# Far counts in 76 blocks, two owners' edges per product, and half of the gated sums on ScalarE and TensorE

## What was changed

1. **Hot blocks.** 76 blocks in place of 88. Ranks 6 to 35 of each segment are taken whole. The first 6 ranks, in which keys that are not far are set to zero, go into `rest` with the last ones; `rest` grows from 640 to 832 columns, and the best 104 of it are taken (13 rounds of `top` in place of 9).
2. **Two owners in one product.** The one-hot weights of an even and an odd owner stand side by side (128 columns), the moving side has the values of both (144 columns): 24 products (L811) per bank in place of 48. The even owner's sums are read on partitions 0 to 63, the odd one's on 64 to 127; the other halves are not read. `take_bank` has four reductions in place of two and writes both halves of `agg`; the DMA and `odd_moved` are gone. Three banks are used instead of four, so the `marks` of the next part go to other banks and wait for both `take_bank`s (before: for the first). The layout of `hot` is [chunk, edge, owner], so `hots_of` repeats each edge's number along the innermost dimension.
3. **Half of the combination.** Blocks 2, 3, 6, 7, 8 and 9 are scaled by ScalarE (`scale_block`, 16 activations), summed over the experts by TensorE with an identity as weights (`block_sum`, 4 fp32 products of 512 columns), and added to x by one VectorE operation (`add_sum`). VectorE combines the other six.
4. **Kept tiles.** VectorE has 10; for 6, ScalarE scales, TensorE sums four experts and x in PSUM, ScalarE copies the sum to `xs`. POOL has no part in it. Stores are of 128 KB.

```diff
-FULL_FAR, REST_FAR, FARCOLS = 36, 72, 88 * FB
+SKIP_FAR, FULL_FAR, REST_FAR, FARCOLS = 6, 36, 104, 76 * FB
...
-        hot = [take([CHUNKS, OWN, BATCH], bf16) for _ in range(2)]
+        hot = [take([CHUNKS, BATCH, OWN], bf16) for _ in range(2)]
...
+        SUMMED = (2, 3, 6, 7, 8, 9)
...
             def mark(g):
 
                 if g:
-                    pe.wait_ge(s["agg_out"], 2 * g - 1)
+                    pe.wait_ge(s["agg_out"], 2 * g)
...
+            def block_sum(b):
+
+                pe.wait_ge(s["scaled"], SUMMED.index(b) + 1)
+                some(pe, s["combined"], b - 1, None)
+                of = eo_back[SLOT_OF[b]]
+                for e in range(EXPERTS):
+                    last = nc.tensor.matmul(block_bank[b % 2], ident[:, :], of[:, :, e * D:(e + 1) * D],
+                                            start=(e == 0), stop=(e == EXPERTS - 1))
+                last.then_inc(s["block_in_psum"], 1)
...
-                    for b in range(BATCH):
-                        at = b % 4 * 3 * ROW
+                    for t in range(BATCH // 2):
+                        at = t % PER_BANK * 2 * 3 * ROW
                         for c in range(CHUNKS):
-                            last = nc.tensor.matmul(sums[k % 2][0:OWN, b // 4, at:at + 3 * ROW], hot[k % 2][:, c, :, b],
-                                                    parts[k % 2][:, c, b, :, :].rearrange("p s v -> p (s v)"),
+                            last = nc.tensor.matmul(sums[k % 2][:, t // PER_BANK, at:at + 2 * 3 * ROW],
+                                                    hot[k % 2][:, c, 2 * t:2 * t + 2, :].rearrange("p u n -> p (u n)"),
+                                                    parts[k % 2][:, c, 2 * t:2 * t + 2, :, :].rearrange("p u s v -> p (u s v)"),
                                                     start=(c == 0), stop=(c == CHUNKS - 1))
...
+            def scale_block(b):
+
+                act.wait_ge(s["gates_ready"], b // PART_BLOCKS + 1)
+                act.wait_ge(eo_loaded[SLOT_OF[b]], 16 * turns(b))
+                for u in range(BLOCK_TILES):
+                    for e in range(EXPERTS):
+                        of = eo_back[SLOT_OF[b]][:, u, e * D:(e + 1) * D]
+                        last = nc.scalar.activation(of, of, ACT.Identity, scale=gates[:, b * BLOCK_TILES + u, e:e + 1])
+                last.then_inc(s["scaled"], 1)
...
-                act.wait_ge(s["agg_out"], 2 * g + 2)
-                act.dma_start(agg[g % 2][OWN:P, :, :], odd[g % 2][:, :, :]).then_inc(odd_moved[g], 16)
                 if g + 1 < PARTS:
                     mark(g + 1)
...
-                                           dloT[:, c * P + BATCH * k:c * P + BATCH * (k + 1)].unsqueeze(1).to_broadcast([P, OWN, BATCH]),
+                                           dloT[:, c * P + BATCH * k:c * P + BATCH * (k + 1)].unsqueeze(2).to_broadcast([P, BATCH, OWN]),
                                            iota_batch, ALU.is_equal)
...
+            def add_sum(b):
+
+                dve.wait_ge(s["block_in_psum"], SUMMED.index(b) + 1)
+                to = xs[:, b * BLOCK_TILES:(b + 1) * BLOCK_TILES, :]
+                V.tensor_tensor(to, to, block_bank[b % 2].rearrange("p (t d) -> p t d", t=BLOCK_TILES), ALU.add).then_inc(s["combined"], 1)
...
                 if g == PARTS - 1:
-                    combine(before.pop(0))
-                    combine(before.pop(0))
+                    for b in (block_of(g - 1, 3), block_of(g, 0), block_of(g, 1)):
+                        add_sum(b)
```

More of the change, by code:

```diff
@@ L960, in _ @@
                                          rows[:, g, :, :, k * HEADS:(k + 1) * HEADS].rearrange("p c o h -> p c h o"), ACT.Identity).then_inc(s["by_head_ready"], 1)
+            mark(0)
+            for g in range(PARTS):
+                if g == PARTS - 1:
+                    for b in (block_of(g - 1, 3), block_of(g, 0), block_of(g, 1)):
+                        scale_block(b)
+                by_heads(g)
+                if g == 2:
+                    scale_block(block_of(g - 1, 3))
                 act.wait_ge(s["exp_in"], g + 1)
@@ L986, in _, with keep_sum @@
                 last.then_inc(s["gated"], 1)
+            def keep_sum(n):
+                act.wait_ge(s["others_in_psum"], n + 1)
+                nc.scalar.activation(xs[:, others[n][1], :], others_bank[n], ACT.Identity).then_inc(s["others_combined"], 1)
+            gate(0)
+            gate(1)
+            for n in range(2, len(others)):
+                gate(n)
+                keep_sum(n - 2)
+            keep_sum(len(others) - 2)
+            keep_sum(len(others) - 1)
         @block.vector
@@ L1590, in combine @@
                 last.then_inc(s["combined"], 1)
+                gated_n[0] += (EXPERTS - 1) * BLOCK_TILES
             for g in range(PARTS):
-                before = [PART_BLOCKS * (g - 1) + b for b in range(PART_BLOCKS)] if g else []
                 hots_of(2 * g)
@@ L1604, in _, with combine_kept @@
                 lowest(2 * g + 1)
-                for b in before[:len(before) // 2]:
-                    combine(b)
+                if g == 2:
+                    add_sum(block_of(g - 1, 3))
+                if g:
+                    combine(block_of(g, 0 if g < PARTS - 1 else 2))
                 take_bank(2 * g)
                 take_bank(2 * g + 1)
-                for b in before[len(before) // 2:]:
-                    combine(b)
+                if g:
+                    combine(block_of(g, 1 if g < PARTS - 1 else 3))
                 merge(g)
                 gating(g)
-            for b in range(KEPT_BLOCKS):
-                combine(BLOCKS + b)
+                if g in (1, 2):
+                    add_sum(block_of(g, 2))
+            def combine_kept(first, n):
+                base = gated_n[0] + (EXPERTS - 1) * first
+                for e in range(EXPERTS):
+                    for u in range(n):
+                        row = xs[:, TILES - PAIR * KEPT + first + u, :]
+                        if e:
+                            dve.wait_ge(s["comb_chain"], base + (e - 1) * n + u + 1)
+                        last = V.scalar_tensor_tensor(row, eo_kept[:, first + u, e * D:(e + 1) * D],
+                                                      gates[:, TILES - PAIR * KEPT + first + u, e:e + 1], row, ALU.mult, ALU.add)
+                        if e < EXPERTS - 1:
+                            last.then_inc(s["comb_chain"], 1)
+                        elif u % PAIR:
+                            last.then_inc(s["combined"], 1)
+            combine_kept(0, 4)
+            combine_kept(4, 4)
+            combine_kept(8, KEPT_TILES - 8)
 _INS = ["x", "adj", "L0_gnn_epsilon", "L0_gnn_W1", "L0_gnn_b1", "L0_gnn_rms_weight", "L0_gnn_W2", "L0_gnn_b2",
```

119 lines of the change are left out of this document (66 added, 53 removed).

## The program it belongs to

```python
x = x + gnn(layernorm(x), adj)            # x: 32 x 256 x 128, adj: 32 x 256 x 256
# ffn on layernorm(x), M = 8192 nodes in its edge list of 524288 edges plus one self loop per node:
h = (x_flat @ W_gat).reshape(M, HEADS, NUM_EXPERTS)       # 4 heads, 4 experts
e = leaky_relu(a_src[src] + a_dst[dst])                   # one score per edge and head
alpha = softmax of e over the edges that share dst
agg = segment_sum(h[src] * alpha, dst) + b_gat            # 16 numbers per node
scores = layernorm(agg, ln_gamma, ln_beta).mean over heads
w = softmax(top 2 of 4 scores)                            # gates, zero for the other two experts
for ei in range(4):
    out += gate[ei] * (gelu(x @ We1[ei] + be1[ei]) @ We2[ei] + be2[ei])
x = x + out
```

## Baseline

| | us |
|---|---|
| median of 3 runs | 1136.98 (1136.52 to 1142.64) |
| profiled execution, its own time | 1138.47 |
| its span | 1136.7 |
| VectorE busy | 904.1 (80%) |
| TensorE busy | 801.8 (71%), mean granted clock 0.768 |
| GpSimd busy | 609.0 (54%) |
| ScalarE busy | 436.9 (38%) |

### Its profile

How to read it: one execution, slowest core, us unless ns; L and a number is a source line. 1 busy time by engine, 2 the same in 40 slices (tenths; PEclk the granted TensorE clock), 3 DMA queues, 4 the chain that set the end, 5 groups by cost and what they waited for, 6 DMA issues and landing times. The chain is left out here.

```text
span 1136.7 us, 17715 instructions
## 1 busy us (share of the span) xinstructions
PE 801.8 (71%) x5180; PEld 684.2 (60%) x5180; DVE 904.1 (80%) x3070; ACT 436.9 (38%) x1069; POOL 609.0 (54%) x553
## 2 busy tenths in 40 slices
PE   0003999999999969969999999999995505040130
PEld 0003778878888858848888888888883404040130
DVE  7998899867888859996999303888887488889877
ACT  1008899965555526525555553000001213021203
POOL 2000000027777750377777777888887778787004
PEclk9999788879999969979999998555555555555555
DMA  8000111122222102212222200000000113425001
GB/s 253 4 0 14 38 45 44 33 54 50 49 56 57 18 8 43 78 47 66 84 65 84 83 10 8 7 7 7 7 7 10 43 16 102 139 66 174 19 23 37
DMA packets 73043, 55.45 MB, mean 49 GB/s; under 512 B 32534, under 2 KB 65689, under 8 KB 72988
## 3 DMA queue, kind: packets, MB, share of 16 engines
q1 hardware_dynamic: 56140, 48.72, 13.5%
q0 software_dynamic: 16384, 5.54, 5.4%
q10 hardware_dynamic: 464, 0.59, 0.2%
HBM read 36.65 MB, written 17.76 MB: 48 GB/s over the span
## 5 line engine op out<-in xcount | busy, mean ns | idle before, releaser
L555 POOL DMA_INDIRECT sb_arena<-table,sb_arena x384 | 460.8, 1200 | 169.8 <-issue 116.7
L539 POOL DMA_INDIRECT sb_late<-lists,sb_window_at x128 | 128.1, 1001 | 282.4 <-DMA lists<-sb_arena 240.7
L1314 DVE TENSOR_TENSOR sb_late<-sb_far_lo,sb_iota_lo 128x1792 bf16<-128x1792 bf16 x88 | 96.1, 1092 | 84.0 <-PE ps_four L730 79.5
L730 PE MATMUL ps_four<-sb_late 128*128 128x64 bf16 x1232 | 159.2, 301 | 4.2 <-DVE sb_late L1316 0.3
L730 PEld LDWEIGHTS ps_four<-sb_late 128*128 128x128 bf16 x1232 | 141.8, 143 | 21.4 <-DVE sb_late L1316 18.1
L703 PE MATMUL ps_four<-sb_we,sb_arena 128*128 128x128 f32 x1024 | 131.9, 282 | 0.0
L703 PEld LDWEIGHTS ps_four<-sb_we,sb_arena 128*128 128x128 f32 x1024 | 119.7, 192 | 14.7 <-issue 14.7
L695 PE MATMUL ps_H<-sb_x2nT,sb_we 128*128 (+1 forms) x512 | 124.7, 388 | 0.0
L896 ACT ACTIVATE sb_arena<-ps_H,sb_be_c 128x256 f32<-128x256 f32 x256 | 107.1, 470 | 30.7 <-PE ps_H L695 28.9
L695 PEld LDWEIGHTS ps_H<-sb_x2nT,sb_we 128*128 128x128 f32 x512 | 95.2, 196 | 11.0
L821 ACT ACTIVATE sb_arena<-sb_arena,sb_owner_mid 128x368 f32<-128x368 f32 x128 | 76.9, 601 | 52.7 <-DVE sb_arena L1057 49.8
(11 more groups left out here) (247 smaller groups left out, 1416.9 us busy)
## 6 DMA issues: line engine op xcount, KB each, us to landing
outputs<-sb_arena SPq DMA_DIRECT2D x24, 512.0 KB, 2.6
sb_arena<-outputs SPq DMA_DIRECT2D x12, 1024.0 KB, 6.3
sb_arena<-in_adj SPq DMA_DIRECT2D x32, 256.0 KB
sb_arena<-table,sb_arena POOLq DMA_INDIRECT x384, 2.8
sb_x2nT<-in_L_ffn_edge_index SPq DMA_DIRECT2D x8, 512.0 KB, 7.6
sb_xs<-in_x SPq DMA_DIRECT2D x32, 128.0 KB, 2.2
out_x<-sb_xs SPq DMA_DIRECT2D x16, 256.0 KB, 2.6
sb_late<-lists,sb_window_at POOLq DMA_INDIRECT x128
```

The source lines that it names most:

```text
L539: pool.indirect_dma_start(bk.bitcast(i32)[:, p * WINDOW:(p + 1) * WINDOW], None, lists, bass.IndirectOffsetOnAxis(ap=window_at[:, p:p + 1] ...
L555: pool.indirect_dma_start(rows[:, g, c, o, :], None, table[0:M, :], bass.IndirectOffsetOnAxis(ap=idxT[:, at:at + 1], axis=0), bounds_check ...
L730: last = nc.tensor.matmul(ps_F, hot_lo[k][:, :, c], hot_hi[k][:, :, c], start=(first and c == 0), stop=(end and c == FB - 1))
L1314: V.tensor_tensor(hot_lo[k], far_lo[:, bass.ds(b * FB, FB)].unsqueeze(1).to_broadcast([P, P, FB]), iota_lo[:, :, :], ALU.is_equal)
```

## A guess before measuring

TensorE bounds the hot blocks, VectorE's order the parts, with gathers as part 3's second condition. Gates at 1088.9, kept tiles 12.6 and storing 7.5 gave span 1109.0, 27.7 less; forecast 1109.3 us, range 1098 to 1121.

## Timing with the edit

The kernel now needs 3.1% less time.

The changed kernel took 1101.14 us in the median of 4 runs (1100.29 to 1107.98), the kernel before 1137.19 in 4 runs beside them: a ratio of 0.969, with an interval of 0.966 to 0.972. 36 us went; 27.7 were forecast. The profiled execution took 1101.01 us, with a span of 1099.2. The same kernel, run again later (e11), took 1103.16 (0.969, interval 0.968 to 0.971).

A forecast was written before the change was run, and what follows sets the result against it.

The forecast's parts named there:

- The point on which the sum turned: Parts behind the hot blocks: work leaving VectorE pays at once, until part 3 waits for gathers, which have 8 us to spare.
- the two conditions: Start of part 3: TensorE's sums allow `weights` at 1040.0, the gathers at 1039.8; 1040.0 taken, where it was 1060.7.
- the cover: VectorE's 64.4 us wait ahead of the first hot blocks, claimed to hide 13 us of extra `top` rounds.
- Products: Banks of each part: 24 products of 144 columns take 4.4 us a bank instead of 5.95; two banks save 3.1.
- Gathers: Last gathers of part 3: 6.3 us earlier by hot blocks, 9.9 by half the holds, 3 later by one-hot weights; at 1037.3.
- Storing 7.5 as before: End of the kernel: 7.5 us of storing behind the last operation, taken as unchanged.
- GpSimd starved by longer one-hot operations: Rival, parts: one-hot and two-input operations hold gathers for all their length, 48.6 us; gathers at 1076, time 1148; chance 0.04.
- Gathers held as long as before: Rival, part 3: holds stay although half the combinations went; `weights` at 1049.7, +9.7, time 1119; chance 0.12.
- One-hot weights at two per cycle: Rival, parts 0 to 2: they end 10.2 us earlier, gathers at 1034.3 bind; time 1106; chance 0.08.
- products that gain nothing: Rival, banks: wider products still take 5.95 us a bank, 3.1 lost in each part; time 1122; chance 0.07.
- a clock that stays low in the sums: Rival, sums and kept tiles: TensorE stays at 1.2 GHz, +3.8 and +1.9; time 1115; chance 0.12.
- the second path: Rival, `rest`: its 104 places do not hold all left, so all edges are gone over again, for milliseconds; chance 0.01.

The follow-up runs named there:

- e11: The changed kernel itself, run again later with no edit: 1103.16 us.
- e12: Changed kernel with 7.4 us of repeated reductions added on VectorE in part 1 and the loads of blocks 10 and 11 held until the last gathers landed: 1101.08 us.
- e4: Changed kernel with one-hot weights laid out as chunk, odd or even, owner, pair, so the innermost dimension walks over edges: 1093.47 us.
- e1: Kernel before with only the 76 hot blocks in place of 88: 1130.47 us.
- e8: Kernel before with 76 hot blocks, plus a wait for the operation just before after every four combining operations on VectorE: 1119.25 us.
- e7: Changed kernel with the kept tiles as before, 8 on VectorE, 8 scaled by ScalarE and added by GpSimd, stores of 256 KB: 1110.67 us.
- e10: Changed kernel with the walking one-hot layout, short gaps in the combinations, and loads of blocks 10 and 11 held until the last gathers landed: 1095.21 us.
- e9: Changed kernel with the walking one-hot layout and short gaps in VectorE's combinations: 1094.44 us.
- e3: Changed kernel with 7.4 us of repeated reductions added on VectorE in part 1: 1106.71 us.
- e6: Changed kernel with 48 one-owner products a bank, the odd owners' DMA and the old one-hot layout again, still on three banks: 1108.72 us.

## Review

### Why the prediction was right, and where it was off

*The point on which the sum turned held.* Work leaving VectorE paid until part 3 waited for gathers: the one long wait ahead of `weights` is there, and e12 shows that VectorE has 7 us to spare. But the two conditions did not meet. The forecast had sums and gathers end within 3 us of each other; the sums were ready 8.7 us sooner than ScalarE began on the gathers.

*Hot blocks*: 12 x 1.85 us gone, the cover kept, as forecast. *One-hot weights*: 7.0 forecast, 6.90 measured.

*Products*: 4.4 a bank forecast, 2.94 to 3.07 measured at a granted clock of 0.50 to 0.52: 24 of 144 columns cost 0.12 each, as much as each of the 48 of 72. Halving the count halved the time; the 0.060 that I added per product for 72 more columns was not there. At a granted clock of 1.00 (874 to 876 us) 24 took 1.66. It was overlooked that the four reductions of a bank cost 1.86, not 1.45.

*Part 0*: no gain of its length was forecast; 51.5 us (846.25 to 897.72) came for 57.0, most of it by the products and the missing DMA. The exponentials did wait behind the marks, 3.04 us, but no longer, since the marks' products ran at a granted clock of 1.00 (0.91 and 0.81 for two each, where four took 2.93). *Parts 1 and 2*: 55.7 and 55.8 for a forecast of 57.0 and 56.3.

*Sums on TensorE*: 1039.0 forecast, 1025.3 measured. Part 2 ended 9.7 sooner than forecast, and the clock rose during block 7 (0.50 at 1009 to 1016, 0.99 at 1017 to 1026), which left ScalarE to set the pace.

*Gathers*: 13.2 us sooner forecast, 16.5 measured at `by_head`. Beside the hot blocks 46.6 us above 1.0 a gather became 40.6: 6.0, forecast 6.3. Behind them 28.1 (of the kernel before, 861.5 to 1050 us, the row below) became 18.8 (152.8 for 134, e4 above): the four holds of 19.75 became one of 2.1, so 17.6 less, where "half the runs, half the holds" gave 9.9; the rest grew by 8.3, where 3 was put on the one-hot weights. The hot blocks had also begun 1.3 sooner than before. That the two errors offset one another was luck: e1, with every run left, had five holds and not four, and e11, the changed kernel itself, had two (2.71 and 3.12) where the profile above has one, so the count of holds does not scale with that of runs (e8 tells on what it hangs).

```profile
L555 POOL DMA_INDIRECT sb_arena<-table,sb_arena x123 | 151.1, 1229 | 37.5 <-issue 37.5
```

*The end* was the largest error. "Storing 7.5 as before" became 2.85. The term was taken over as if it were all storing; 2.9 us of it were GpSimd's drain, which went with GpSimd's additions, and the two waits of SyncE fell from 4.9 to 1.1 us. e7 puts all of it on the kept tiles' part of the change. The sum of the errors is the difference of the spans: `weights` 3.6, path to the gates 0.6, kept tiles 1.0, end 4.6, together 9.8 (1109.0 - 1099.2).

*The rivals*: GpSimd starved by longer one-hot operations did not come; beside them a gather takes up to 1.97 us in place of 1.00, but is not held for all of their length. The 1148 of that rival also counts 3 us of the one-hot weights twice, as they are in the 1037.3 already. Gathers held as long as before is what e1 shows, but for the hot blocks alone. One-hot weights at two per cycle (6.90 measured), products that gain nothing (2.94 for 5.95) and a clock that stays low in the sums (0.99 from 1017 us) fell by the rows above; the second path was not taken.

### What to carry to other kernels

Before a stage is made shorter, ask what the next one waits for second: here the hot blocks brought 6 us alone and 14 on top of the rest (1115.28 to 1101.14), since each of two conditions hid the other. A DMA issued by GpSimd can be held by a run of VectorE's combining operations until the run ends (up to 7.95 us for a gather of 1.0 here); a short wait after every four of them freed it, and cost 0.8 us in 32. Keep the innermost dimension of every 16-bit operand walking: the repeat cost 6.90 us for 3.70. Look at what lies behind the last operation too, and at the queues' instructions there: where GpSimd worked until the end, its drain ended the program, 7.9 us behind its last addition.

### What the runs showed that was not expected

- A product of 128 x 144 with 16-bit operands took no longer than one of 64 x 72 (2.94 for 24, 5.95 for 48), at a granted clock of 0.50 to 0.52.
- Beside runs of 32, gathers were held over up to 26 instructions of VectorE, up to 7.95 us, and came free 0.9 to 1.0 us after the last one.
- The last gathers land 2.7 us behind their start with quiet DMA queues (e10, e12), 5.2 to 6.9 beside two loads of 1 MB (e9, e3, e6).
- At the end of the program SyncE waited 3.1 us in every kernel in which GpSimd worked in the tail, and 0.2 in the changed one. The view names TensorE's queue; the instruction that ended last was GpSimd's drain of 8.42 us.
